# A perceiver layer on one core: another order in every phase, part of the last projection ahead, and unread products on TensorE

**Profiler page.** The page is one execution under the profiler, slowest core; times in us unless marked ns, Lnnn a source line. Parts: engine busy times, 40 slices in busy tenths (PEclk is TensorE's granted clock), DMA queues, the critical chain, the costliest instruction groups (busy, mean ns, idle before and its releaser), DMA issues.

```text
span 1106.0 us, 12743 instructions
## 1 busy us (share of the span) xinstructions
PE 943.5 (85%) x4007; PEld 491.5 (44%) x4042; DVE 903.5 (82%) x1210; ACT 755.4 (68%) x1320; POOL 857.9 (78%) x617
## 2 busy tenths in 40 slices
PE   6765698899989998999999998999899999777755
PEld 4441344354545453544545454545355454432333
DVE  2312687889998999899998999899989998799935
ACT  1216566787598769877798759876887768655524
POOL 0532999797979988897979797988879797989700
PEclk9778799999999999999999999999999999889967
DMA  9633252414205440525233420544042302200000
GB/s 342 218 131 123 107 178 91 164 60 165 109 21 191 159 166 20 192 77 177 91 120 118 169 111 20 191 153 172 20 172 96 115 20 82 110 0 1 27 12 20
DMA packets 22059, 124.71 MB, mean 113 GB/s; under 512 B 3496, under 2 KB 4136, under 8 KB 9449
## 3 DMA queue, kind: packets, MB, share of 16 engines
q1 hardware_dynamic: 16376, 89.09, 22.1%
q10 hardware_dynamic: 5616, 34.81, 8.2%
HBM read 115.23 MB, written 8.65 MB: 112 GB/s over the span
## 4 chain that ended last, share of the span: by engine, by line
PE 32%; ACT 22%; DVE 21%; POOL 10%; issue 9%; DMA 3%; SPq 1%; ACTq 0%; DVEq 0%; POOLq 0%
PE bank L977 19%; DVE state L853 10%; PE acc L977 10%; ACT decay L641 6%; POOL state L576 5%; DVE sg L902 2%; POOL rstd L539 2%; DVE hid L911 2%; DMA brep<-b_scratch 2%; POOL w L607 2%; ACT u L732 2%; ACT soft L627 2%; DVE hm L915 2%; ACT L740 2%; PE bank L1095 2%
## 5 line engine op out<-in xcount | busy, mean ns | idle before, releaser
L853 DVE TENSOR_TENSOR_SCAN state<-decay,state 128x512 f32<-128x512 f32 (+1 forms) x352 | 589.7, 1696 | 64.7 <-ACT decay L641 48.2
L576 POOL TENSOR_TENSOR state<-w,brep 128x512 f32<-128x512 f32 (+1 forms) x352 | 612.4, 1765 | 24.2 <-PE acc L977 24.0
L977 PE MATMUL acc<-state,ident 128*128 128x512 f32 x832 | 406.6, 608 | 12.9 <-DVE state L853 8.8
L641 ACT ACTIVATE decay<-delta,neg_a 128x496 f32<-128x496 f32 x512 | 327.3, 669 | 75.6 <-DVE state L853 68.9
L977 PEld LDWEIGHTS acc<-state,ident 128*128 128x128 f32 x832 | 148.0, 193 | 166.2 <-issue 110.3
L584 POOL TENSOR_TENSOR state<-state 128x512 f32<-128x512 f32 x96 | 122.2, 1273 | 61.5 <-DVE state L853 61.5
L668 ACT ACTIVATE sg<-bank,ag 128x512 f32<-128x512 f32 x64 | 43.6, 682 | 62.1 <-PE bank L977 61.4
L977 PE MATMUL bank<-xn_t,in_w 128*128 128x512 f32 x128 | 63.6, 632 | 7.6 <-DVE u L969 5.6
L607 POOL TENSOR_TENSOR w<-delta,u 128x512 f32<-128x512 f32 x32 | 39.9, 1266 | 36.2 <-ACT delta L764 36.2
L977 PE MATMUL bank<-out_w,u 128*128 128x256 f32 x256 | 57.4, 382 | 6.7 <-DVE u L844 6.7
L977 PE MATMUL bank<-u,xp_w 128*81 128x512 f32 x64 | 41.1, 803 | 19.2 <-ACT u L740 19.2
(11 more groups left out here) (137 smaller groups left out, 1306.8 us busy)
## 6 DMA issues: line engine op xcount, KB each, us to landing
keys<-in_keys_t SPq DMA_DIRECT2D x32, 1028.0 KB, 4.8
keys<-in_keys_n SPq DMA_DIRECT2D x32, 1024.0 KB
brep<-b_scratch ACTq DMA_DIRECT2D x32, 1024.0 KB, 6.8
x_scratch<-x_in SPq DMA_DIRECT2D x8, 512.0 KB, 2.6
res<-x_scratch SPq DMA_DIRECT2D x8, 512.0 KB, 3.2
out<-res SPq DMA_DIRECT2D x8, 512.0 KB, 8.6
x_in<-in_x SPq DMA_DIRECT2D x7, 512.0 KB, 5.4
brep<-in_w_gateT SPq DMA_DIRECT2D x1, 1024.0 KB, 13.4
```

Of the source, the lines that this page charges most:

```text
L576: nc.gpsimd.tensor_tensor(state[state_buffer(odd, g)][:, 0:count, :], w[:, m, :].unsqueeze(1).to_broadcast((P, count, TOK)), brep[:, n:n + ...
L641: last = nc.scalar.activation(decay[:, to + i, :, 1:LEN], d, ACT.Exp, scale=neg_a[:, m, n + i:n + i + 1])
L853: nc.vector.tensor_tensor_scan(flat, decay[:, of:of + count, :, :].rearrange("p c q l -> p (c q l)"), flat, 0.0, ALU.mult, ALU.add).then_i ...
L977: return nc.tensor.matmul(o, l, r, start=first, stop=last)
```

**Old kernel.**

| | before |
|---|---|
| time, median of 3 | 1105.43 us (1104.5 to 1112.4) |
| the profiled execution: its time, its span | 1107.78 us, 1106.0 us |
| busy: TensorE, VectorE, GpSimd, ScalarE | 85%, 82%, 78%, 68% |
| mean granted TensorE clock | 0.942 |

**Task.**

```python
def xattn(x, c):                      # x normalised
    q, k, v = x @ Wq.T + bq, c @ Wk.T + bk, c @ Wv.T + bv
    a = softmax(q @ k.T / 16)
    return (x + a @ v) @ Wo.T + bo

def mixer(x):                         # x normalised; a state space of 16 states per channel
    h = x @ in_w.T + in_b             # 512 channels
    u = silu(conv3(h) + conv_b)       # depthwise, over the tokens
    dlr, B = split(u @ x_proj_w.T + x_proj_b)          # 64 and 16
    delta = softplus(dlr @ dt_w.T + dt_b)
    s_t = exp(delta_t * -exp(A_log)) * s_(t-1) + delta_t * u_t * B_t
    return (sum_n s_t + u * D) @ out_w.T + out_b

def ffn(x):                           # x normalised; quantised weights (-1, 0, 1) and activations
    return bitlinear(silu(bitlinear(x, w_gate)) * bitlinear(x, w_up), w_down)

x = x + xattn(layernorm(x), ctx); x = x + mixer(layernorm(x)); x = x + ffn(layernorm(x))
```

**Modification.** Every table of steps is replaced (of `PRE` and `POST` only the lines spoken of here are shown). The two taps of the convolution, the three steps behind the score maximum, and the three behind the hidden maximum become parts with steps of their own. The absolute sums of the feed-forward weights and what hangs on them get later steps. Three of the four terms of the last block's output projection are computed in phase 8, into other banks. In phases 0 and 9, and at the start, TensorE multiplies a tile of ones by itself, into a bank that nobody reads before it is written again.

```diff
 POST = [
-    ("x_turn", [10]),   ("x_max", [10]),   ("scale_x", [11]),
-    ("h_max", [22, 32, 55, 73]),
+    ("x_turn", [7]),    ("x_max", [9]),    ("scale_x", [12]),
+    ("h_max", [19, 31, 54, 72]),  ("h_floor", [21, 31, 60, 72]),  ("h_scale", [22, 32, 67, 73]),
...
 PRE = [
-    ("score", [9, 12, 23, 29]),   ("s_max", [14, 16, 28, 33]),
-    ("conv", [59, 61, 66, 66]),
+    ("score", [6, 11, 23, 30]),   ("s_max", [13, 16, 25, 33]),
+    ("s_neg", [14, 17, 26, 34]),  ("s_bias", [14, 20, 28, 36]),
+    ("tap0", [59, 62, 65, 65]),   ("tap2", [60, 62, 65, 66]),
...
 LAST = [
-    ("out_proj", [8, 11]),  ("x2", [4, 14]),  ("x_turn", [20]),
-    ("up", [21, 21, 27, 28, 41, 51, 78, 81]),  ("h_max", [33, 52, 76, 86]),
-    ("h_turn", [38, 42, 86, 87]),  ("down", [40, 73, 86, 87]),  ("finish", [68, 73, 87, 87]),
+    ("out_proj", [1, 8]),   ("x2", [3, 7]),   ("x_turn", [23]),
+    ("up", [26, 27, 27, 34, 49, 65, 75, 75]),  ("h_max", [35, 42, 64, 73]),
+    ("h_turn", [44, 62, 85, 86]),  ("down", [46, 69, 87, 87]),  ("finish", [49, 62, 87, 87]),
...
+WARM = {
+    ("turn1", 0): 2, ("query", 0): 1, ("score", 0): 1, ("score", 1): 4, ("attend", 0): 1, ("p_turn", 1): 1,
+    ("attend", 1): 1, ("attend", 2): 1, ("p_turn", 3): 1, ("attend", 3): 1, ("turn2", 0): 12, ("mix_in", 0): 1,
+    ("mix_in", 2): 1, ("x_proj", 0): 6, ("dt", 0): 1, ("dt", 2): 4,
+    ("x_turn", 0): 18, ("up", 0): 2, ("up", 1): 2, ("up", 3): 2, ("h_turn", 0): 2, ("down", 0): 1, ("up", 4): 1,
+    ("up", 7): 2, ("h_turn", 2): 2, ("h_turn", 3): 2, ("down", 3): 1,
+}
 PREPARE = [
-    ("qk", [5]), ("vo", [9]), ("vo_rep", [10]), ("vo_evac", [14]), ("mixer_weights", [6]),
-    ("abs_sum", [6, 11, 14, 14]), ("total", [12]), ("scales", [23]), ("quantise", [44, 50, 52, 59]),
+    ("qk", [6]), ("vo", [7]), ("vo_rep", [8]), ("vo_evac", [38]), ("mixer_weights", [29]),
+    ("abs_sum", [8, 22, 24, 39]), ("total", [35]), ("scales", [42]), ("quantise", [29, 48, 54, 57]),
...
+TAIL = [("out_ahead", [70, 72, 74, 76])]
...
+                for stage, part, g in TAIL_AGENDA[step] if scan and not pre else ():
+                    yield part, j - 1, g, 1 - par
...
+            nc.scalar.activation(esum[:, 0:1], eps4[:, 0:1], ACT.Exp).then_inc(prep_a, 1)   # ScalarE, at the start
...
-                        nc.vector.tensor_tensor(r, bank[:, (A, B)[g], :], r, ALU.add).then_inc(x2_ready, 1)
+                        nc.vector.tensor_tensor(r, bank[:, ((A, B) if scan else (D, E))[g], :], r, ALU.add)\
+                            .then_inc(x2_ready, 1)
...
+            def keep_warm(n):
+                for _ in range(n):
+                    mm(decay[:, 2, 0:BSEQ // 2, 1:LEN], ones[:, :],
+                       ones[:, 0:LEN - 1].unsqueeze(1).to_broadcast((P, BSEQ // 2, LEN - 1)))
+            pe.wait_ge(zeroed, 1)
+            pe.wait_ge(prep_p, PREP_P)
+            keep_warm(10)
...
+                def out_tile(m, i, odd):
+                    return mm(bank[:, (D, E)[i // 2], (i % 2) * DIM:(i % 2 + 1) * DIM],
+                              u[odd][:, m, i * P:(i + 1) * P], out_w[:, m, :], m == 0 and i % 2 == 0,
+                              m == TILES - 1 and i % 2 == 1)
...
                 for part, b, g, odd in slots("tensor", j, par, pre, scan, post):
+                    if not scan:
+                        keep_warm(WARM.get((part, g), 0))
...
                     elif part == "out_proj":
...
+                            else:
+                                last = out_tile(TILES - 1, i, par)
                         last.then_inc(mixed, 1)
+                    elif part == "out_ahead":
+                        reach(pe, y_ready, b, TILES - 1)
+                        reach(pe, delta_ready, b, TILES)
+                        for m in range(TILES - 1):
+                            out_tile(m, g, odd)
```

More of the change, by code:

```diff
@@ L37 @@
 POST = [
-    ("x_max", [10]),
-    ("x_evac", [13]),
-    ("h_turn", [29, 35, 68, 78]),
-    ("h_evac", [32, 36, 71, 77]),
-    ("h_max", [22, 32, 55, 73]),
[L43 to L54, removed]
@@ L55 @@
-    ("hidden", [16, 19, 25, 29, 44, 49, 66, 69]),
-    ("out_proj", [2, 2]),
-    ("rstd3", [6]),
+    ("x_turn", [7]),
+    ("rstd3", [3]),
+    ("gate", [15, 18, 21, 23, 42, 45, 59, 69]),
+    ("scale_h", [25, 33, 70, 75]),
+    ("xn3", [9]),
+    ("h_max", [19, 31, 54, 72]),
+    ("h_turn", [27, 33, 72, 78]),
+    ("h_scale", [22, 32, 67, 73]),
+    ("h_evac", [30, 35, 74, 80]),
+    ("x2", [4, 5]),
+    ("stats3", [5]),
+    ("y_last", [0]),
+    ("up", [9, 12, 17, 23, 37, 43, 48, 67]),
+    ("x_max", [9]),
@@ L58 @@
+    ("tanh", [14, 18, 19, 24, 40, 46, 52, 68]),
+    ("h_floor", [21, 31, 60, 72]),
+    ("out_proj", [2, 2]),
+    ("hidden", [15, 18, 21, 30, 43, 50, 64, 69]),
+    ("finish", [32, 66, 76, 83]),
+    ("x_evac", [13]),
+    ("scale_x", [12]),
+    ("down", [32, 57, 74, 80]),
 ]
 PRE = [
-    ("p_evac", [19, 28, 34, 41]),
-    ("conv", [59, 61, 66, 66]),
-    ("mix_in", [58, 58, 60, 61]),
-    ("turn1", [2]),
-    ("zt_evac", [26, 33, 40, 44]),
-    ("x_proj", [67]),
-    ("x_dbl", [72]),
-    ("p_sum", [19, 30, 37, 43]),
@@ L68 @@
[L68 to L79, removed]
-    ("stats2", [52]),
[L81 to L96, removed]
+    ("xn1", [5]),
+    ("query", [6]),
+    ("exp", [13, 19, 29, 37]),
+    ("softplus", [84, 87]),
+    ("x_dbl", [72]),
+    ("turn2", [55]),
+    ("p_last", [14, 23, 31, 37]),
+    ("xn2", [54]),
+    ("p_turn", [12, 26, 31, 39]),
@@ new lines @@
+    ("tap0", [59, 62, 65, 65]),
+    ("p_sum", [16, 26, 33, 42]),
+    ("b_load", [77, 79, 79, 87]),
+    ("stats1", [0]),
+    ("attend", [13, 26, 34, 42]),
+    ("rstd2", [52]),
+    ("evac1", [7]),
+    ("evac2", [56]),
+    ("z_evac", [20, 29, 35, 44]),
+    ("tap2", [60, 62, 65, 66]),
+    ("zt_evac", [26, 31, 38, 45]),
+    ("attn_out", [45, 46]),
+    ("rstd1", [0]),
+    ("q_evac", [9]),
+    ("x1", [49, 51]),
+    ("s_neg", [14, 17, 26, 34]),
+    ("s_max", [13, 16, 25, 33]),
+    ("p_evac", [17, 27, 33, 40]),
@@ L97 @@
+    ("x_proj", [67]),
+    ("add2", [63]),
+    ("mix_in", [56, 56, 58, 59]),
+    ("times_u", [81, 81, 85, 87]),
+    ("dt", [73, 78, 85, 87]),
+    ("silu", [62, 67, 67, 67]),
+    ("u_evac", [57, 61, 63, 63]),
+    ("turn1", [4]),
+    ("s_bias", [14, 20, 28, 36]),
+    ("score", [6, 11, 23, 30]),
+    ("z_turn", [23, 30, 36, 44]),
+    ("add1", [40]),
+    ("stats2", [52]),
 ]
 LAST = [
[L102 to L118, removed]
-    ("y_last", [2]),
-    ("scale_x", [8]),
-    ("x2", [4, 14]),
-]
@@ L124 @@
-PREPARE = [
[L125 to L133, removed]
+    ("x_evac", [17]),
+    ("finish", [49, 62, 87, 87]),
+    ("h_floor", [39, 44, 67, 85]),
+    ("h_turn", [44, 62, 85, 86]),
+    ("stats3", [9]),
+    ("scale_h", [34, 35, 63, 70]),
+    ("x_turn", [23]),
+    ("xn3", [0]),
+    ("up", [26, 27, 27, 34, 49, 65, 75, 75]),
@@ new lines @@
+    ("down", [46, 69, 87, 87]),
+    ("h_scale", [39, 49, 70, 86]),
+    ("y_last", [2]),
+    ("out_proj", [1, 8]),
+    ("h_evac", [34, 49, 75, 87]),
+    ("scale_x", [6]),
+    ("tanh", [18, 33, 33, 33, 39, 62, 62, 62]),
+    ("x2", [3, 7]),
+    ("hidden", [26, 33, 39, 42, 56, 63, 66, 73]),
+    ("h_max", [35, 42, 64, 73]),
+    ("rstd3", [37]),
+    ("gate", [18, 27, 27, 39, 49, 56, 63, 69]),
+    ("x_max", [12]),
+]
+WARM = {
[5 more added lines that the diff above has]
+}
@@ L134 @@
+PREPARE = [
+    ("quantise", [29, 48, 54, 57]),
+    ("vo_rep", [8]),
+    ("qk", [6]),
+    ("total", [35]),
+    ("scales", [42]),
+    ("vo", [7]),
+    ("vo_evac", [38]),
+    ("mixer_weights", [29]),
+    ("abs_sum", [8, 22, 24, 39]),
 ]
@@ L189 @@
 LAST_AGENDA = _agenda(("post", LAST))
+TAIL = [
+    ("out_ahead", [70, 72, 74, 76]),
+]
+TAIL_AGENDA = _agenda(("tail", TAIL))
 def perceiver_layer(nc, t, out):
@@ L245, in perceiver_layer @@
         unmagic = sb("unmagic", [P, 1])
+        ones = sb("ones", [P, P])
         neg1 = sb("neg1", [P, GROUPS])
@@ L313, in perceiver_layer @@
         bv_rep = stage[:, 1800:2056].rearrange("p (o m) -> p o m", o=2)
-        ones = stage[:, 2056:2184]
         sums = stage[:, 2184:2187]
@@ L377, in perceiver_layer @@
         h_ready = sem("h_ready", TILES)
-        conv_done = sem("conv_done", 2 * TILES)
+        tap0_done = sem("tap0_done", TILES)
+        tap2_done = sem("tap2_done", TILES)
         u_ready = sem("u_ready", TILES)
@@ L520, in _ @@
         def _(pool):
-            nc.gpsimd.memset(ones, 1.0).then_inc(prep_p, 1)
+            nc.gpsimd.memset(ones[:, :], 1.0).then_inc(prep_p, 1)
             nc.gpsimd.memset(eps4[:, :], EPS).then_inc(prep_p, 1)
@@ L646, in phase @@
                         nc.scalar.activation(neg_a[:, :, :], neg_a[:, :, :], ACT.Exp).then_inc(prep_a, 1)
-                        act.wait_ge(prep_a, 1)
+                        act.wait_ge(prep_a, 2)
                         nc.scalar.activation(neg_a[:, :, :], neg_a[:, :, :], ACT.Copy, scale=-1.0).then_inc(prep_a, 1)
-                        act.wait_ge(prep_a, 2)
```

(45 more changed lines are left out.)

**Effect.** New time over old: 0.9752, so faster.

The changed kernel takes 1078.05 us (median, 1074.13 to 1079.94) beside 1106.49 us for the kernel before: a ratio of 0.9752, with a 95% interval of 0.9714 to 0.979. The forecast was 1085 us, with a range of 1069 to 1098.

What follows compares the result with a forecast made beforehand. Mid-run TensorE, VectorE and GpSimd share the limit; the change acts mostly at the ends, where one block's chain runs alone. Gains 8.3 + 6.7 + 5.4 + 3 = 23.4 us, less 3, gave 1085 us, range 1069 to 1098.

Steps and rivals of the forecast that it cites:

- Order of the first phase: First phase: scores and bias copies go ahead of the value weights, so the first softmax maximum follows the weight sum; 8.3 us.
- Clock in the first phase: Input product, x projection and attention output run at full rate if unread products hold TensorE's clock up; 6.7 us.
- Early projection: End: three quarters of the last projection's 7.19 us move under the scan; 5.4 us.
- Clock at the end: End stretch at granted clock 0.57: TensorE's 7.87 busy us would be 4.5 at full clock; some 3 us.
- The middle: The new order of the seven phases between the ends counts as nothing, give or take 8 us.
- The 3 us taken off: Deduction of 3 us from the sum, for products landing on the path and TensorE's wait on the later total.
- The loss that was feared: Seven middle phases: earlier feed-forward transposes stall the scan 4 us each, 28 in all, about 1118 us; chance of slower 0.05.

**Why the prediction was right, and where it was off.**

The main cause of the measured 2.5% is the first phase: the first scan of VectorE starts 15.55 us earlier, of 27.8 us between the two profiled spans (1106.0 and 1078.2 us). It comes in two parts that add up, a shorter row of waits ahead of the first softmax, and unread products that keep TensorE at its upper clock.

- **Order of the first phase, forecast 8.3 us, right in kind.** The forecast was that the first score maximum would follow the first weight sum, because the scores no longer stand behind the value weights. It moved from 35.2 to 27.4 us; TensorE starts the scores at 21.1 us, ahead of the value weights, and before it did at 33.1, behind them. Putting the old order back in phase 0 alone put the maximum back to 35.6 us, and the first scan from 93.35 to 99.97: of 8.1 us at the maximum 6.6 reach the scan, where the forecast had the whole arrive. Where the other 1.5 us go, and which of the moves in phase 0 gives the gain, was not tried. That the path carries such a delay on is shown by the kernel with only the old steps for the preparation of the weights: the first bias of the softmax came 19.0 us later and the first scan 18.8.
- **Clock in the first phase, forecast 6.7 us, right in kind and too small.** Without any product the first scan came at 102.37 us, 9.0 later, and the granted clock between 60 us and that scan was 0.78; with them it was 0.97 from 58 us to the scan. The forecast also gave the clock the wrong place in part: the attention's output, counted at 1.6 us, takes 7.19 us in the new order without the products, too, while 3.5 of the 9.0 us lie ahead of it, where the forecast counted nothing. The Trainium skill says on its page "TensorE: Matmul & The Clock Gate", section "What's actually happening", that "the default state is throttled, and activity releases the throttle", with 1.2 and 2.4 GHz as the two states. The trace agrees: four records of the same product take 1.00 us in one kernel and 1.86 in another, and work that nobody reads is enough to hold the clock.
- **Early projection, forecast 5.4 us.** Three quarters of the last block's output projection left the end, as forecast: 7.17 us of TensorE behind the last `y`, the operation that ends a block's scan, became 1.99, and the residual additions behind it are over 4.8 us sooner. But with the whole projection put back, the stretch behind the last `y` grew by 3.3 us only. In the changed kernel TensorE fell to its lower level before the feed-forward and in that one it didn't, which is worth the 1.4 us between the two figures.
- **Clock at the end, forecast 3 us; the step that failed here is the order of the last phase, which the forecast took to be neutral.** From the residual additions to the end of the kernel it takes 48.3 us, beside 47.7 in the kernel before: no gain where 3 us were forecast. With the old steps in the last phase and the products kept, it takes 45.9 us; with the new steps and no products, 52.8. So, by one profile of each, the products give 1.8 us in the old order, from whose trace the forecast's 3 us were read, and 4.5 in the new one; and the new order costs 2.4 us with them and 5.1 without. Why it costs that was not tried. Of 8.4 us forecast for the end, the early projection included, 4.16 arrived.
- **The middle, forecast as nothing, give or take 8 us; this term was mis-sized most.** It gave 8.1 us, from the first scan to the last `y`. With the old order in phases 1 to 8 alone, the six full phases took 724.67 us instead of 715.88 and the last scan phase 107.88 instead of 103.91; in the six phases the scans' wait for their decays rose from 12.7 to 27.0 us. That the order is the cause is shown; which of its many moves does it was not tried.
- **The 3 us taken off, for products on the path and TensorE's wait for the later total.** Some products do lie on the path: at the end four records of 1.65 and four of 0.84 us stand in the chain, in the first phase two of 0.83. That the first phase gave 15.55 us against 15.0 forecast does not clear the deduction: there two misses cancel, 6.6 for 8.3 and 9.0 for 6.7.

The total came out 7 us below the forecast: the middle gave 8 more, the deduction of 3 does not show in the sum, and the end gave 4 less. So part of the closeness is luck, as misses of both signs cancel. The loss that was feared, a scan stalled in each middle phase by earlier transposes, did not come; the phases are 119.3 us in the mean instead of 120.3. The 1118 us given for it do not follow from the forecast's own terms either: 28 us on top of 1085 are 1113.

**What to carry to other kernels.**

In a start or an end where one block's chain runs alone, read the granted clock of that stretch first: where it is far below 1 and TensorE has idle time, products that nobody reads can give back more than a reordering (9.0 beside 6.6 us in the first phase here). Whether the two add up has to be measured: they did in the first phase; in the last one, by one profile of each, the products mostly made good what the new order had cost, and the old order with the products was some 2.4 us shorter. Look for parts that stand ahead of the first real work on an in-order engine for no reason but their place in a table. Tables of steps are fitted to each other: put one back alone, and the mixture may be slower than either whole.

**What the runs showed of the hardware.**

In phase 9 TensorE idles about 3 us behind a dense stretch of 18 unread products (7.69 us), and the idle can end on either level of the clock. After 2.82 us, in the kernel with the whole projection at the end, it was still at the upper one, and so it was after 3.16 us in the kernel with the old middle; after 3.19, 3.20 and 3.24 us in four others it fell. Where it held, 46.9 us pass from the residual additions to the end in both kernels; where it fell, 48.2 and 48.3 us in two with the same phase 9. The length of the idle alone doesn't settle it: a later idle of 2.46 us, the same in the changed kernel and in the one with the old order in phase 0, left the clock up in the first (the next unread products 1.00 us) and down in the second (1.86 us), where the end took 49.4 us.
